# The low part of V moves from VectorE to GpSimd, by way of an f32 copy on ScalarE

## The chip, the core and the metric

The kernel runs on one core of a Trainium2 chip. The metric is the device time of one launch in microseconds (us). Five engines work side by side and wait for each other by semaphores: TensorE (PE; PEld is its weight load), VectorE (DVE), ScalarE (ACT), GpSimd (POOL) and SyncE (SP). TensorE writes its products to PSUM. In this kernel GpSimd works only on data in SBUF.

## What is computed

A graph block on 3125 nodes of 256 features: a layer norm, a graph convolution over 50000 edges, a four-layer transformer with linear attention ("mix"), and a mixture of eight experts. The change lies in the attention of the mix layers:

```python
q = softmax(split(x @ Wq) * scale, axis=-1)
k = softmax(split(x @ Wk) * scale, axis=-2)
v = split(x @ Wv)
context = einsum('bhnd,bhne->bhde', k, v)
out = einsum('bhnd,bhde->bhne', q, context)
```

All is f32 in the reference. The kernel keeps the precision by splitting an f32 operand into a high and a low fp16 part, hi = fp16(x) and lo = fp16(x - hi), and by three products, hi hi + hi lo + lo hi.

## The kernel before

The 3125 rows are 25 tiles of 125 rows; five tiles make a group, so there are 5 groups. A layer has two phases. In the first (`phase_a` on each engine) a loop over the 5 groups makes keys, queries and values and sums the context over all rows; behind it the context is turned, joined with the output weights, and the second phase (attention out, feed-forward, and the gather of edges in between) runs over the groups again. The first phase takes some 80 us of a layer, there are four layers, so 20 turns of it in all. The order of work on each engine is written out by hand, engine by engine; each engine's queue runs strictly in that order.

One turn for group n, engine by engine:

- TensorE: `k_product` (keys of group n), `context(n-1)`, `qv_product` of tiles 0 and 1, `turn_q(n-1)`, `turn_k`, then `qv_product` of tiles 2, 3, 4 with transposes between them. q and v of a tile share one bank of `TM` (q in columns 0 to 255, v in 256 to 511); there are two banks, so tile j waits until `qv_evac` says that tile j-2 has been read. The last group of a layer has no `k_product` behind it: `context` follows at once.
- ScalarE: the exponentials of the keys, `v_hi(j)` (the v half of `TM` to fp16, line 1012), `q_exp(j)` (line 1029), `q_hi` (line 1002), `kt_hi` (the turned keys to fp16, line 1035), and the high part of a slice of wb.
- VectorE: the maxima of the keys and the rescaling of the context (line 1446), then `qv(j)` for each tile: maximum of q (line 1456), low part of V (line 1457), q minus its maximum (line 1460, which signals `qv_evac`); between the tiles `q_lo` and `kt_lo` (line 1415), behind tiles 3 and 4 the sums of q (`q_sum`, line 1468) and their reciprocals.
- GpSimd: `q_norm`, five divisions of the q rows (line 462), three behind the first sums and two behind the second, then `split_b`, two operations on a slice of wb (lines 426 and 428). Behind the last group come eight gathers (line 447) and `rstd` of the next norm (line 368).

`context` needs both parts of V and of the keys. Before, it waits for `qv_evac` of all five tiles, line 1457 being ahead of line 1460 on VectorE:

```python
pe.wait_ge(S["qv_evac"], (n + 1) * TG + 1)
```

Of the kernel before, what the change touches and what calls it, by code (L numbers as in the profile page):

```python
# [23 lines left out]
ALU = mybir.AluOpType  # L24
ACT = mybir.ActivationFunctionType
# [5 lines left out]
TT = 125  # L31
TG = 5
# [38 lines left out]
def build(nc, a):  # L71
    ctx = ExitStack()
    with ctx:
# [50 lines left out]

        V0 = 11400
        V = KV[:TT, V0:V0 + TG * D].bitcast(F16).rearrange("p (s n) -> p s n", s=2)
        KE = hid32[:, 0:KC * GT].rearrange("p (c n) -> p c n", c=KC)
        KT = hid32[:TT, KC * GT:KC * GT + 2 * TG * P].bitcast(F16).rearrange(
            "p (s m j c) -> p s m j c", s=2, m=KC, j=TG)
# [82 lines left out]

        UX, U1, U2, U3 = Unit("x"), Unit("1"), Unit("2"), Unit("3")

        names = """edge_consts dst_float list_step bn_step xn_hl_hi xn_hl_lo xn_stored z_init ctx_scl fac ctx_turned k_sum consts consts0 prm0_loaded prm_loaded wa_loaded wa_used wa_step wa_split wb_loaded wb_used wb_split k_mm k_max v_hi q_max qv_mm qv_evac q_exp q_sum q_rinv q_norm q_turned q_hi q_lo ke ke_turned kt_hi kt_lo ctx_zero ctx_mm ctx_acc ctx_lo bo_loaded bo_up m_mm m_sum m_hi m_lo ao_mm ao_evac f1_mm g_hi g_lo f2_mm f2_evac eps_ready out_stored held dst_loaded cnt cnt_mm g_list list_ready consts1 bias_step oh_loc oh_done agg_mm agg_add gw_loaded zs z_turned zt t_mm t_evac t_stat bn_mv bn_b xhl_loaded xhl_used th_relu th_hi th_lo y_mm y_evac y_stat r_relu r_turned x1 x_in_loaded x_in_used x_plus mw_loaded mw_used mw_split rw_lo x_tok log_mm log rt comb cbg cb_turned ct cb_mm cb_add e1_mm eg_hi eg_lo e2_mm e_out""".split()
        S = {n: sem(n) for n in names}

        x_loaded = [sem(f"x_loaded{u}") for u in range(2)]
# [140 lines left out]
        def _(pool):  # L359
            pool.sem_inc(S["wa_used"], 1)  # L360
            pool.sem_inc(S["wb_used"], 1)
            pool.sem_inc(S["q_norm"], 1)
            pool.sem_inc(S["x_tok"], 1)

            def rstd(U, u):
# [88 lines left out]
            with pool.Fori(0, L) as l:  # L454

                def phase_a(g):
                    n = l * NG + g

                    pool.wait_ge(S["q_turned"], n * 3 + 1)
                    for j in range(TG):  # L460
                        pool.wait_ge(S["q_rinv"], 2 * n + (1 if j < 3 else 2))
                        pool.tensor_tensor(QN[:, j, :].rearrange("p (h c) -> p h c", h=HEADS),  # L462
                                           QS[:, j, :].rearrange("p (h c) -> p h c", h=HEADS),
                                           RINV[:, j, :].unsqueeze(2).to_broadcast([TT, HEADS, DH]), ALU.mult)\
                            .then_inc(S["q_norm"], 1)
                    split_b(n, g)

                phase_a(0)
                hold(pool, S["bo_loaded"], 16 * l + 16)
                pool.tensor_scalar(BO, BO, W_UP / HEADS, 0.0, ALU.mult, ALU.add).then_inc(S["bo_up"], 1)  # L470
                with pool.Fori(1, NG) as g:
                    phase_a(g)

                gathers(l * NG, range(EXTRA, 4))
                rstd(U2, l * NG)
                gathers(l * NG, range(4, RING))
                with pool.Fori(0, NG - 1) as g:
                    n = l * NG + g
                    gathers(n + 1, range(0, 4))
                    rstd(U2, n + 1)  # L480
                    gathers(n + 1, range(4, RING))
                    rstd(U1, n + NG)
                gathers(l * NG + NG, range(EXTRA))
                rstd(U1, l * NG + 2 * NG - 1)
# [46 lines left out]
        def _(pe):  # L531
# [158 lines left out]
            with pe.Fori(0, L) as l:  # L690

                pe.wait_ge(S["wa_used"], l * NG + NG + 1)
                pe.wait_ge(S["f2_evac"], l * NG * TG + 1)
                def turn_k(n, m):

                    pe.wait_ge(S["ke"], 4 * n + 2 * m + 2)
                    for j in range(TG):
                        last = pe.transpose(KTP[m][:, j, :], KE[:, m, j * TT:(j + 1) * TT], IDF[:, :])
                    last.then_inc(S["ke_turned"], 1)

                def context(n):


                    pe.wait_ge(U1.lo, 3 * (l * NG + NG) + 1)
                    pe.wait_ge(S["q_lo"], 3 * n + 1)
                    pe.wait_ge(S["qv_evac"], (n + 1) * TG + 1)
                    for m in range(KC):
                        pe.wait_ge(S["kt_lo"], KC * n + m + 3)
                        for j in range(TG):
                            for s, (x, y) in enumerate(PASSES):  # L710
                                last = pe.matmul(PT[:, m, :P], KT[:, x, m, j, :], V[:, y, j * D + m * P:j * D + (m + 1) * P],  # L711
                                                 start=(j == 0 and s == 0), stop=(j == TG - 1 and s == 2))
                        last.then_inc(S["ctx_mm"], 1)

                k_product(l, 0, l * NG)
                qv_product(l, 0, l * NG, (0,))

                u4 = l * NG + NG - 1
                qv_product(l, 0, l * NG, (1,))
                turn(U1, u4, H1, {0: (U2.lo, 3 * l * NG + 1)}, (0, 1))  # L720
                turn_k(l * NG, 0)
                qv_product(l, 0, l * NG, (2,))
                turn(U1, u4, H1, {2: (U1.lo, 3 * u4 + 2)}, (2,))
                turn_k(l * NG, 1)
                qv_product(l, 0, l * NG, (3, 4))
                with pe.Fori(1, NG) as g:
                    n = l * NG + g
                    k_product(l, g, n)
                    context(n - 1)
                    qv_product(l, g, n, (0, 1))  # L730

                    pe.wait_ge(S["ctx_acc"], KC * n + KC)
                    turn_q(n - 1, (0, 1))
                    turn_k(n, 0)
                    turn_q(n - 1, (2,))
                    qv_product(l, g, n, (2,))
                    turn_k(n, 1)
                    qv_product(l, g, n, (3, 4))
                context(l * NG + NG - 1)
                pe.wait_ge(S["ctx_acc"], KC * (l * NG + NG) + KC)  # L740

                for m in range(KC):
                    last = pe.transpose(FFP[:, 1, m * P:(m + 1) * P], CTXA[:, m, :], IDF[:, :])
                last.then_inc(S["ctx_turned"], 1)
                turn_q(l * NG + NG - 1)

                pe.wait_ge(S["ctx_lo"], 3 * l + 3)
                for m in range(KC):
                    for s, (x, y) in enumerate(PASSES):
                        last = pe.matmul(FFP[:, 0, m * D:(m + 1) * D], CTX[:, x, m, :],  # L750
                                         WAs[:, y, WO0 + m * D:WO0 + (m + 1) * D], start=(s == 0), stop=(s == 2))
                last.then_inc(S["m_mm"], 1)

                pe.wait_ge(S["m_lo"], 3 * l + 3)
                pe.wait_ge(S["wb_split"], 3 * (l * NG + NG))
                n0 = l * NG
                attention_out(l, 0, n0, (S["qv_evac"], (n0 + NG) * TG + 1), (S["qv_evac"], (n0 + NG) * TG + 1))
                turn(U2, n0, H2, {0: (U1.lo, 3 * (n0 + NG) + 1), 2: (U2.lo, 3 * n0 + 2)})
                step(l, 0, n0, (S["ao_evac"], (n0 + 1) * TG + 1), False, True)
                with pe.Fori(1, NG - 1) as g:  # L760
                    n = l * NG + g
                    step(l, g, n, (S["f2_evac"], n * TG + 1), True, True)
                n4 = n0 + NG - 1
                step(l, NG - 1, n4, (S["f2_evac"], n4 * TG + 1), True, False)
# [178 lines left out]
        def _(act):  # L943
# [62 lines left out]
            def phase_a(l, g, n, with_q):  # L1006
# [3 lines left out]
                def v_hi(j):  # L1010
                    act.wait_ge(S["qv_mm"], n * TG + j + 1)
                    act.activation(V[:, 0, j * D:(j + 1) * D], TM[:TT, j % 2, D:2 * D], ACT.Copy).then_inc(S["v_hi"], 1)

                for m in range(KC):
                    for p, (off, w) in enumerate(PARTS):
# [209 lines left out]
        def _(v):  # L1225
# [200 lines left out]
            def phase_a(l, g, n, with_q):  # L1426
# [23 lines left out]
                def qv(j):  # L1450
                    if j == 0:

                        v.wait_ge(S["q_norm"], n * TG + 1)
                    q = TM[:TT, j % 2, 0:D].rearrange("p (h c) -> p h c", h=HEADS)
                    v.wait_ge(S["v_hi"], n * TG + j + 1)
                    v.tensor_reduce(QMX[:, j, :], q, AX, ALU.max).then_inc(S["q_max"], 1)
                    v.tensor_tensor(V[:, 1, j * D:(j + 1) * D], TM[:TT, j % 2, D:2 * D], V[:, 0, j * D:(j + 1) * D],
                                    ALU.subtract)
                    v.wait_ge(S["q_max"], n * TG + j + 1)
                    v.tensor_tensor(QS[:, j, :].rearrange("p (h c) -> p h c", h=HEADS), q,  # L1460
                                    QMX[:, j, :].unsqueeze(2).to_broadcast([TT, HEADS, DH]), ALU.subtract)\
# [463 lines left out]
```

## Time and profile before

| | |
|---|---|
| median of 3 runs | 1807.98 us (1807.32 to 1813.56) |
| profiled execution | 1806.72 us |
| its span | 1805.0 us |
| TensorE matmul busy | 1523.2 us, 84% |
| VectorE busy | 1227.3 us, 68% |
| ScalarE busy | 971.4 us, 54% |
| GpSimd busy | 718.1 us, 40% |
| chain that ended last | PE 62%, DVE 14%, ACT 11%, issue 8%, POOL 3% |

The shares are means over stages with different limits. For a change inside one stage the chain of waits and the timeline of that stage say more: in a timeline row the first number is the start, the second the duration, and a bracket at the end gives the idle time of that engine ahead of it and what ended it. An operation's next start on the same engine is often earlier than its end in the row, so what an operation costs its engine is read from start to start.

### The profile page before, as it was taken

The page shows a single profiled execution, that of the slowest core. Times are in us where ns is not written, and L with a number is a line of the kernel's source. Part 1 is how long each engine was busy: PE and PEld are TensorE (multiplying, and loading weights), DVE is VectorE, ACT ScalarE, POOL GpSimd, SP SyncE. Part 2 cuts the span into 40 slices and gives each one's busy share as a digit, 9 for nine tenths or more (in the row PEclk, how much of TensorE's full clock was granted, in tenths as well). Part 3 has the DMA queues.
Part 4 walks back from the last instruction along what each step waited for, and adds up shares of the span by engine and source line. Part 5 has one row for each costly group of instructions (what it writes and reads, how often), then busy time and mean ns, then how long its engine had stood idle before and what let it go on. Part 6 is the DMA issues. An engine that isn't in the chain of part 4 may idle for free.

```text
span 1805.0 us, 41000 instructions
## 1 busy us (share of the span) xinstructions
PE 1523.2 (84%) x11587; PEld 1243.2 (69%) x11587; DVE 1227.3 (68%) x3646; ACT 971.4 (54%) x2287; POOL 718.1 (40%) x805
## 2 busy tenths in 40 slices
PE   0486899979599998959999887999898678999998
PEld 0265788866488876648888565887765566777777
DVE  6888677759677766967775796776554575555555
ACT  6664566645456664545665454555547533454444
POOL 4334666603656651356764236665431130000000
PEclk9999899999899999989999997999998758999999
DMA  5211332310133320023332012388722110000000
GB/s 118 77 31 47 86 85 80 87 27 28 55 82 85 87 78 16 28 61 88 93 87 71 12 33 68 85 76 73 71 72 63 58 57 1 15 0 14 14 15 15
DMA packets 66827, 101.14 MB, mean 56 GB/s; under 512 B 28284, under 2 KB 47762, under 8 KB 66706
## 3 DMA queue, kind: packets, MB, share of 16 engines
q0 software_dynamic: 23424, 63.99, 16.8%
q1 hardware_dynamic: 43282, 35.69, 7.6%
q8 instruction: 57, 0.93, 0.2%
q14 instruction: 64, 0.52, 0.1%
HBM read 93.24 MB, written 6.40 MB: 55 GB/s over the span
## 4 chain that ended last, share of the span: by engine, by line
PE 62%; DVE 14%; ACT 11%; issue 8%; POOL 3%; DVEq 1%; DMA 1%; ACTq 0%; SPq 0%; POOLq 0%
PE FFP L561 25%; PE TM L561 21%; PE TM L637 6%; ACT PT L961 3%; ACT FT L959 3%; PE FFP L790 2%; POOL KV L447 2%; PE PT L711 2%; PE PT L553 2%; DVE X L1509 1%; ACT HID L1023 1%; DVE ST L1514 1%; DVE HID L1415 1%; PE TM L882 1%; PE PT L613 1%
## 5 line engine op out<-in xcount | busy, mean ns | idle before, releaser
L447 POOL DMA_INDIRECT KV<-xn_hl,IDXR x488 | 470.6, 964 | 258.9 <-issue 135.5
L561 PE MATMUL FFP<-FT,WBs 128*128 (+2 forms) x1920 | 288.2, 302 | 18.5 <-DVE FT L1256 16.5
L561 PE MATMUL TM<-WBs,HID 128*125 128x256 f16 x2400 | 282.7, 276 | 11.9 <-DVE X L1509 11.8
L561 PEld LDWEIGHTS TM<-WBs,HID 128*125 128x125 f16 x2400 | 269.7, 139 | 16.4 <-issue 13.7
L561 PEld LDWEIGHTS FFP<-FT,WBs 128*128 128x128 f16 x1920 | 189.2, 99 | 96.6 <-issue 14.3
L959 ACT ACTIVATE FT<-PT,PRM 128x250 f32 (+3 forms) x240 | 133.2, 555 | 208.5 <-PE PT L553 208.5
L1072 ACT ACTIVATE HID<-FFP,PRM 128x375 f16<-128x375 f32 x320 | 168.2, 526 | 135.2 <-PE FFP L561 135.2
L1529 DVE TENSOR_TENSOR HID<-FFP,HID 128x375 f16<-128x375 f32 x320 | 147.4, 480 | 49.1 <-ACT FFP L1074 48.5
L1202 ACT ACTIVATE HID<-FFP,EB 128x375 f16<-128x375 f32 (+1 forms) x160 | 83.7, 523 | 150.6 <-PE FFP L561 150.6
L561 PE MATMUL TM<-KV,HID 128*125 128x256 f16 (+1 forms) x1200 | 154.6, 277 | 5.9 <-DVE X L1840 3.8
L1074 ACT ACTIVATE FFP<-FFP,PRM 128x375 f32<-128x375 f32 x320 | 159.5, 498 | 0.0
L561 PE MATMUL TM<-WAs,FT 128*125 128x512 f16 x600 | 143.7, 381 | 12.8 <-DVE QS L1460 12.2
L561 PEld LDWEIGHTS TM<-KV,HID 128*125 128x125 f16 x1200 | 133.3, 137 | 19.6 <-DVE X L1818 11.7
L561 PE MATMUL FFP<-FT,KV 128*128 (+2 forms) x960 | 145.7, 303 | 0.3 <-issue 0.3
L462 POOL TENSOR_TENSOR QN<-QS,RINV 125x256 f32<-125x256 f32 x100 | 59.0, 615 | 213.3 <-DVE RINV L1472 213.3
L1509 DVE SCALAR_TENSOR_TENSOR X<-TM,X 125x256 f32 (+1 forms) x200 | 83.2, 418 | 76.1 <-PE TM L583 62.3
L1818 DVE SCALAR_TENSOR_TENSOR X<-TM,Z,X 125x256 f32 (+1 forms) x200 | 92.7, 478 | 60.6 <-PE TM L561 60.5
L637 PE MATMUL TM<-KV,OH 128*125 128x256 f16 x976 | 126.7, 273 | 1.6 <-DVE OH L1392 1.6
L961 ACT ACTIVATE PT<-PT,PRM 128x250 f32<-128x250 f32 (+1 forms) x240 | 127.5, 531 | 0.0
L1256 DVE TENSOR_TENSOR FT<-PT,FT 128x500 f32 (+1 forms) x132 | 77.7, 589 | 72.2 <-ACT PT L961 71.6
L561 PEld LDWEIGHTS FFP<-FT,KV 128*128 128x128 f16 (+1 forms) x960 | 94.2, 99 | 40.9 <-issue 7.3
L1809 DVE TENSOR_TENSOR HID<-FFP,HID 128x375 f16<-128x375 f32 (+1 forms) x160 | 72.9, 477 | 69.0 <-ACT FFP L1204 68.5
(226 smaller groups left out, 2641.4 us busy)
## 6 DMA issues: line engine op xcount, KB each, us to landing
STB<-in_wb SPq DMA_DIRECT2D x20, 410.0 KB, 3.5
KV<-xn_hl,IDXR POOLq DMA_INDIRECT x488
STA<-in_wa SPq DMA_DIRECT2D x25, 205.0 KB, 2.9
WBs<-in_mw SPq DMA_DIRECT2D x5, 819.5 KB, 4.3
X<-in_x SPq DMA_DIRECT2D x5, 560.0 KB
xn_hl<-KV SPq DMA_DIRECT2D x5, 560.0 KB
QS<-in_x SPq DMA_DIRECT2D x5, 560.0 KB
out<-X SPq DMA_DIRECT2D x5, 560.0 KB
```

The costliest lines, as they stand in the source:

```text
L447: pool.indirect_dma_start(out=GAT[:, r, c, :], out_offset=None, in_=a["xn_hl"], in_offset=bass.IndirectOffsetOnAxis(ap=IDXR[:, r, 2 * c:2 ...
L561: last = pe.matmul(out, lhs(x, k), rhs(y, k), start=(k == 0 and s == 0), stop=(not more and k == chunks - 1 and s == len(PASSES) - 1))
L637: last = pe.matmul(TM[:TT, u % 2, :D], OH[:, u, c, :], GAT[:, u, c, s * D:(s + 1) * D], start=(c == 0 and s == 0), stop=(c == EC - 1 and s ...
L959: act.activation(ft(0, c, g * GT + off, w), ps, ACT.Identity, bias=bias[:, c:c + 1], scale=scale[:, c:c + 1]).then_inc(U.hi, 1)
L961: act.activation(ps, ps, ACT.Identity, bias=bias[:, c:c + 1], scale=scale[:, c:c + 1]).then_inc(U.hi, 1)
L1072: act.activation(HID[:, 0, m, off:off + w], ps, ACT.Gelu, bias=PRM[:, 8 + m:9 + m], scale=1 / W_UP).then_inc(S["g_hi"], 1)
L1074: act.activation(ps, ps, ACT.Gelu, bias=PRM[:, 8 + m:9 + m], scale=1 / W_UP).then_inc(S["g_hi"], 1)
L1202: act.activation(HID[:, 0, 2 * q + m, off:off + w], ps, ACT.Gelu, bias=EB1[:, ds(e * KC + m, 1)], scale=1 / W_UP).then_inc(S["eg_hi"], 1)
L1256: v.tensor_tensor(FT[:, 1, :, ds(g * GT + off, w)], PT[:, i % 2, 0:500].rearrange("p (c w) -> p c w", c=KC)[:, :, :w], FT[:, 0, :, ds(g * ...
L1509: v.scalar_tensor_tensor(x, TM[:TT, j % 2, :D], scale, x, ALU.mult, ALU.add).then_inc(evac, 1)
L1529: v.tensor_tensor(HID[:, 1, m, off:off + w], FFP[:, 2 * (m % 2) + p, :w], HID[:, 0, m, off:off + w], ALU.subtract).then_inc(S["g_lo"], 1)
L1818: v.scalar_tensor_tensor(xt_, TM[:TT, j % 2, :D], CB[:, :, :].rearrange("p t e -> p (t e)")[:, ds(g * (TG * E) + e + j * E, 1)], xt_, ALU. ...
```

## The change

ScalarE makes a second copy of each v tile, in f32, into a free stretch of the buffer `KV` (`VF`), right behind the fp16 copy. GpSimd subtracts the fp16 part from it and writes the low part. VectorE's subtraction from PSUM is gone. Both copies signal `v_hi`, so VectorE's `qv(j)` waits for both; `context` waits for a new semaphore `v_lo`; and ScalarE's first f32 copy of a group waits until the five `v_lo` of the group before are done.

```diff
+        VF = KV[:TT, V0 - TG * D:V0]
...
+            pool.sem_inc(S["v_lo"], 1)
...
+                    def v_lo(j):
+
+                        pool.wait_ge(S["v_hi"], 2 * (n * TG + j) + 2)
+                        pool.tensor_tensor(V[:, 1, j * D:(j + 1) * D], VF[:, j * D:(j + 1) * D],
+                                           V[:, 0, j * D:(j + 1) * D], ALU.subtract).then_inc(S["v_lo"], 1)
+
+                    for j in range(TG - 1):
+                        v_lo(j)
                     pool.wait_ge(S["q_turned"], n * 3 + 1)
                     for j in range(TG):
+                        if j == 3:
+                            v_lo(TG - 1)
                         pool.wait_ge(S["q_rinv"], 2 * n + (1 if j < 3 else 2))
...
                     pe.wait_ge(S["q_lo"], 3 * n + 1)
-                    pe.wait_ge(S["qv_evac"], (n + 1) * TG + 1)
+                    pe.wait_ge(S["v_lo"], (n + 1) * TG + 1)
...
                     act.activation(V[:, 0, j * D:(j + 1) * D], TM[:TT, j % 2, D:2 * D], ACT.Copy).then_inc(S["v_hi"], 1)
+                    if j == 0:
+                        act.wait_ge(S["v_lo"], n * TG + 1)
+                    act.activation(VF[:, j * D:(j + 1) * D], TM[:TT, j % 2, D:2 * D], ACT.Copy).then_inc(S["v_hi"], 1)
...
-                    v.wait_ge(S["v_hi"], n * TG + j + 1)
+                    v.wait_ge(S["v_hi"], 2 * (n * TG + j) + 2)
                     v.tensor_reduce(QMX[:, j, :], q, AX, ALU.max).then_inc(S["q_max"], 1)
-                    v.tensor_tensor(V[:, 1, j * D:(j + 1) * D], TM[:TT, j % 2, D:2 * D], V[:, 0, j * D:(j + 1) * D],
-                                    ALU.subtract)
```

GpSimd's queue in a turn of the first phase, before (QN is the divided q, `q_rinv` the reciprocals):

```order
L461 ISA [waits q_turned]
L462 TENSOR_TENSOR QN<-QS,RINV 125x256 [waits q_rinv] x3
L461 REGISTER_ALU
L462 TENSOR_TENSOR QN<-QS,RINV 125x256 [waits q_rinv] x2
L426 TENSOR_SCALAR STB<-STB 128x820 [waits wb_split]
```

And in the change, from v_lo of tile 3 on (line 464 is v_lo, lines 474 and 428 are the old 462 and 426):

```order
L464 TENSOR_TENSOR KV<-KV 125x256 [waits v_hi]
L469 ISA
L473 ISA [waits q_turned]
L474 TENSOR_TENSOR QN<-QS,RINV 125x256 [waits q_rinv] x3
L463 ISA
L464 TENSOR_TENSOR KV<-KV 125x256 [waits v_hi]
L473 REGISTER_ALU
L474 TENSOR_TENSOR QN<-QS,RINV 125x256 [waits q_rinv] x2
L428 TENSOR_SCALAR STB<-STB 128x820 [waits wb_split]
```

Four subtractions now stand ahead of the first three divisions and the fifth stands between them and the last two.

ScalarE's queue in the middle of a turn, from `q_hi` of the last pair (line 1002) to the v copy of tile 3 (line 1012), with `kt_hi` (line 1035) and `q_exp` (line 1029), before:

```order
L1002 ACTIVATE FT<-PT 128x2x125
L1032 REGISTER_ALU
L1035 ACTIVATE HID<-FFP 125x640
L1011 REGISTER_ALU
L1012 ACTIVATE KV<-TM 125x256
L1029 ACTIVATE QS<-QS 125x256
L1032 REGISTER_ALU
L1035 ACTIVATE HID<-FFP 125x640
```

And in the change (line 1027 is the f32 copy; 1014, 1024, 1044 and 1050 are the old 1002, 1012, 1029 and 1035):

```order
L1014 ACTIVATE FT<-PT 128x2x125
L1047 REGISTER_ALU
L1050 ACTIVATE HID<-FFP 125x640
L1023 REGISTER_ALU
L1024 ACTIVATE KV<-TM 125x256
L1027 ACTIVATE KV<-TM 125x256
L1044 ACTIVATE QS<-QS 125x256
L1047 REGISTER_ALU
L1050 ACTIVATE HID<-FFP 125x640
```

Every v copy is followed by its f32 copy, so all that stands behind it on ScalarE, the second `kt_hi` among it, has one more operation ahead.

## Rows read from the trace of the kernel before

**Rows 1.** Chain of waits, layer 1, group 2: start, us, engine, tile, line.

```profile
434.43 1.50 PE TM L561 x6
...
444.46 0.15 ACT FT L1002
```

**Rows 2.** Timeline, layer 1, group 3: start, us, engine, line, operation, out<-in.

```profile
445.92 0.40 ACT L1012 ACTIVATE KV<-TM 125x256 f16<-125x256 f32 x1
...
446.19 0.44 ACT L1029 ACTIVATE QS<-QS 125x256 f32<-125x256 f32 x1
...
446.75 0.74 ACT L1035 ACTIVATE HID<-FFP 125x640 f16<-125x640 f32 x1
...
447.51 0.38 ACT L1012 ACTIVATE KV<-TM 125x256 f16<-125x256 f32 x1
...
447.69 0.81 DVE L1415 SCALAR_TENSOR_TENSOR HID<-FFP,HID 125x640 f16<-125x640 f32 x1
...
448.10 0.69 ACT L1035 ACTIVATE HID<-FFP 125x640 f16<-125x640 f32 x1
...
448.75 0.41 DVE L1457 TENSOR_TENSOR KV<-TM,KV 125x256 f16<-125x256 f32 x1
449.08 0.41 DVE L1460 TENSOR_TENSOR QS<-TM,QMX 125x256 f32<-125x256 f32 x1
...
449.41 0.81 DVE L1415 SCALAR_TENSOR_TENSOR HID<-FFP,HID 125x640 f16<-125x640 f32 x1
...
449.63 1.50 PE L561 MATMUL TM<-WAs,FT 128*125 128x512 f16 x6 [0.32 <-DVE QS L1460]
...
452.50 1.76 POOL L462 TENSOR_TENSOR QN<-QS,RINV 125x256 f32<-125x256 f32 x3 [8.73 <-DVE RINV L1472]
...
454.18 1.84 PE L711 MATMUL PT<-KV,HID 125*128 125x128 f16 x30
```

**Rows 3.** Timeline, layer 1, end of group 0.

```profile
404.10 0.82 DVE L1415 SCALAR_TENSOR_TENSOR HID<-FFP,HID 125x640 f16<-125x640 f32 x1 [0.41 <-ACT HID L1035]
...
407.19 1.76 POOL L462 TENSOR_TENSOR QN<-QS,RINV 125x256 f32<-125x256 f32 x3 [18.71 <-DVE RINV L1472]
...
408.28 1.84 PE L711 MATMUL PT<-KV,HID 125*128 125x128 f16 x30
```

**Rows 4.** Groups of instructions: form, count | busy us, mean ns | idle before.

```profile
L462 POOL TENSOR_TENSOR QN<-QS,RINV 125x256 f32<-125x256 f32 x100 | 59.0, 615 | 213.3 <-DVE RINV L1472 213.3
L428 POOL TENSOR_TENSOR WBs<-STB,WBs 128x820 f32 x16 | 28.6, 1788 | 3.6 <-POOL STB L426 3.6
L420 POOL TENSOR_TENSOR WAs<-STA,WAs 128x410 f32 x4 | 4.0, 988 | 0.9 <-POOL STA L418 0.9
...
L961 ACT ACTIVATE PT<-PT,PRM 128x250 f32<-128x250 f32 (+1 forms) x240 | 127.5, 531 | 0.0
```

**Rows 5.** Timeline, ends of layers 1 and 3; second row from the end: granted clock 0.55.

```profile
468.76 1.85 PE L711 MATMUL PT<-KV,HID 125*128 125x128 f16 x30 [2.42 <-DVE QS L1460]
...
470.16 1.19 POOL L462 TENSOR_TENSOR QN<-QS,RINV 125x256 f32<-125x256 f32 x2 [0.70 <-DVE RINV L1472]
...
481.47 0.45 DVE L1519 BATCH_NORM_AGGREGATE MV<-ST 125x2 f32<-125x6 f32 x5
...
485.56 0.20 POOL L368 TENSOR_SCALAR VE<-MV 125x5 f32<-125x5 f32 x1
...
1082.76 3.28 PE L711 MATMUL PT<-KV,HID 125*128 125x128 f16 x30 [2.42 <-DVE QS L1460]
...
1084.00:1086.00 2.00, 2.00 (x21) 0.55 0.00 0
...
1099.99 0.20 POOL L368 TENSOR_SCALAR VE<-MV 125x5 f32<-125x5 f32 x1 [0.74 <-DVE MV L1519]
```

**Rows 6.** Timeline, layer 1, group 3: GpSimd's split and VectorE's rescaling.

```profile
442.01 1.75 POOL L428 TENSOR_TENSOR WBs<-STB,WBs 128x820 f32 x1 [0.23 <-POOL STB L426]
...
442.52 1.51 DVE L1446 TENSOR_SCALAR HID<-HID,FAC 128x128 f32<-128x128 f32 x2
```

More of the change, by code:

```diff
@@ L213, in build @@
         UX, U1, U2, U3 = Unit("x"), Unit("1"), Unit("2"), Unit("3")
-        names = """edge_consts dst_float list_step bn_step xn_hl_hi xn_hl_lo xn_stored z_init ctx_scl fac ctx_turned k_sum consts consts0 prm0_loaded prm_loaded wa_loaded wa_used wa_step wa_split wb_loaded wb_used wb_split k_mm k_max v_hi q_max qv_mm qv_evac q_exp q_sum q_rinv q_norm q_turned q_hi q_lo ke ke_turned kt_hi kt_lo ctx_zero ctx_mm ctx_acc ctx_lo bo_loaded bo_up m_mm m_sum m_hi m_lo ao_mm ao_evac f1_mm g_hi g_lo f2_mm f2_evac eps_ready out_stored held dst_loaded cnt cnt_mm g_list list_ready consts1 bias_step oh_loc oh_done agg_mm agg_add gw_loaded zs z_turned zt t_mm t_evac t_stat bn_mv bn_b xhl_loaded xhl_used th_relu th_hi th_lo y_mm y_evac y_stat r_relu r_turned x1 x_in_loaded x_in_used x_plus mw_loaded mw_used mw_split rw_lo x_tok log_mm log rt comb cbg cb_turned ct cb_mm cb_add e1_mm eg_hi eg_lo e2_mm e_out""".split()
+        names = """edge_consts dst_float list_step bn_step xn_hl_hi xn_hl_lo xn_stored z_init ctx_scl fac ctx_turned k_sum consts consts0 prm0_loaded prm_loaded wa_loaded wa_used wa_step wa_split wb_loaded wb_used wb_split k_mm k_max v_hi q_max qv_mm qv_evac v_lo q_exp q_sum q_rinv q_norm q_turned q_hi q_lo ke ke_turned kt_hi kt_lo ctx_zero ctx_mm ctx_acc ctx_lo bo_loaded bo_up m_mm m_sum m_hi m_lo ao_mm ao_evac f1_mm g_hi g_lo f2_mm f2_evac eps_ready out_stored held dst_loaded cnt cnt_mm g_list list_ready consts1 bias_step oh_loc oh_done agg_mm agg_add gw_loaded zs z_turned zt t_mm t_evac t_stat bn_mv bn_b xhl_loaded xhl_used th_relu th_hi th_lo y_mm y_evac y_stat r_relu r_turned x1 x_in_loaded x_in_used x_plus mw_loaded mw_used mw_split rw_lo x_tok log_mm log rt comb cbg cb_turned ct cb_mm cb_add e1_mm eg_hi eg_lo e2_mm e_out""".split()
         S = {n: sem(n) for n in names}
```

## Prediction

> **What bounds the kernel now.** I read the chain of waits first. Only the key/query/value stage of each layer is touched, and there the chain repeats itself once per group of five tiles; [rows 1] shows one turn. It starts with the value product of tile 4 on TensorE (434.43), runs without a gap through the next key product, the context product and the value products of tiles 0 and 1, passes to ScalarE with the q rows (444.46) and comes back to the product of tile 4 at 449.63, so a turn takes 15.20 us, and it is the same for groups 2, 3 and 4. I call the start of that product T. The timeline of that stretch [rows 2] says what stands between ScalarE and the next T: ScalarE copies v of tile 1 (445.92), and takes q_exp, q_hi and then kt_hi (446.75, 0.74 long, so done at 447.49); VectorE takes kt_lo at 447.69, then for tile 2 the maximum, the low part of V (448.75) and the subtraction (449.08); TensorE starts 0.55 after the start of that subtraction. Behind T, VectorE has kt_lo (449.41), tile 3 and the sums, and GpSimd starts the three divisions q_norm at 452.50 = T+2.87. TensorE takes the context product at 454.18 = T+4.55; it waits for nothing there.
>
> **What the subtraction costs VectorE.** In [rows 2] it holds the engine for 0.33 (448.75 to 449.08). That is 100 times 0.33, or 33 us of VectorE. But only what lies in the turn above counts.
>
> **The second copy on ScalarE.** The row after a v copy starts 0.27 later (445.92 to 446.19) [rows 2]. The f32 copy reads the same PSUM columns; I take 0.27, and as the dear end 0.40, since an f32 copy of 250 columns from PSUM takes 531 ns [rows 4] where the v copy takes 400, that is 0.13 more. Below 0.27 I see no reason for a price. The copy of tile 1 stands ahead of kt_hi: this then starts at 447.02, is done at 447.76, and kt_lo follows some 0.05 later, at 447.81 in place of 447.69. VectorE itself is no later: tile 1 waits for the second copy (done near 446.59), then has two operations and q_lo, 0.33 each, until 447.58. From kt_lo to the low part of tile 2 are 1.06; the subtraction takes that slot, at 448.87 in place of 449.08. The second copy of tile 2 is no later than the maximum (kt_hi is followed by the v copy at 447.51; with both copies it ends near 448.45, the maximum would start at 448.54). So **T comes 0.21 earlier per turn**, not 0.33 or 1.65: on this stretch ScalarE's kt_hi takes over from VectorE.
>
> **The wait that is added.** TensorE's context product waited for the subtractions of all tiles on VectorE, and now for all five v_lo of GpSimd. The order of GpSimd's queue decides this: v_lo of tile 4 stands behind the three q_norm, which wait for the sums. In the new order kt_hi for the second half is later by two copies (448.10 + 0.54 + 0.69 gives 449.33), so kt_lo starts at 449.38, that is T-0.04 where it was T-0.22; tile 3 has 0.33 less; q_norm starts at T+2.72. Three of them take 1.76 in that row, v_lo 0.62 as one q_norm does [rows 4], and TensorE starts 0.14 after a releaser's end (449.49 to 449.63 in [rows 2]). That is T+5.24 against T+4.55: **0.69 of stall per turn, with nothing on TensorE's queue to fill it**: behind the wait stand the next group's value products and transposes, and ScalarE and VectorE wait for those. Net +0.48 per turn. For v_lo the cheap end is 0.56 (256 of the 820 columns of 1788 ns), the dear end 0.69 (the line through 820 and 410 columns) [rows 4].
>
> **The first group of a layer.** Its q_norm starts at 407.19, its context product at 408.28, when the three q_norm are not even through [rows 3]. ScalarE has no gap there and VectorE's kt_lo (404.10) waits for it by 0.41, so the second copies of tiles 0, 1 and 2 count in full: +0.81, less 0.33 of VectorE. q_norm at 407.67, context at 407.67 + 1.76 + 0.62 + 0.14 = 410.19: 1.91 late. Less 0.21, T of group 1 is 1.70 late; with three more turns of 0.48, **T of group 4 is 3.14 late**.
>
> **The end of a layer.** The context product of group 4 now waits 2.42 for VectorE and starts at 468.76 = T+3.92 (T is one turn after 449.63, 464.84); it would start at T+5.24, 1.32 more. This is mostly hidden: rstd of the next norm stands on GpSimd behind q_norm, the split of wb and eight gathers, and starts at 485.56, while VectorE's moments are done at 481.92 [rows 5]. GpSimd's q_norm of tile 3 (470.16 = T+5.32) now follows v_lo, at T+5.10, since the sums are no later than that. So a layer is later by 3.14 - 0.22 = 2.92. Cover left in layer 1: 3.6 less 1.5. In the last layer it is gone already: rstd there waited 0.74 for VectorE (1099.99), so the 1.32 counts and the layer loses 3.14 + 1.32 = 4.46. Layer 0 I take with layers 1 and 2.
>
> **At nothing.** ScalarE's new wait at tile 0 asks for the five v_lo of the group before; the context product waited for the same, and the value product that feeds this copy stands behind that on TensorE. What is queued behind it (q_hi, the exponentials) therefore doesn't wait. v_lo of tiles 0 to 3 stand ahead of q_norm, but tile 3's copies end before VectorE's subtraction and sums of 1.3 begin, which cover 0.62. The split of wb, and with it SyncE's loads of wb, moves with GpSimd's q_norm, 0.22 earlier in the turn.
>
> **The sum.** 3 x 2.92 + 4.46 = 13.2 us. Against the profiled execution, 1806.72 + 13.2 = 1819.9; the median of the runs is 1.26 above that execution, so 1821. With v_lo at 0.56 and half the signal time it is 1819. With the copy at 0.40 the turn takes 0.26 more and the first group 0.5 more, 1.3 a layer; with v_lo at 0.69 as well 1.65 a layer: 1828.
>
> **Rivals.**
> *VectorE's relief wins (8%).* If v_lo of tile 4 were done before T+4.55, only the 0.21 of 16 turns would be left, 3.4 us: 1804.6. For it: the releaser ahead of T is VectorE [rows 2]. Against: without any v_lo, the three q_norm end at 452.50 + 1.76 = 454.26, already past the context product's 454.18. It decides at 0.69 of a turn. This is also how the Trainium skill would have it in "Perfetto Trace Analysis", section Optimizing Scalar/DVE Operations: where VectorE is saturated, moving work to ScalarE or even GpSimd may make sense; the rows agree that VectorE hardly idles here, but not that its busy time sets the turn.
>
> *The dear copy (17%).* f32 out of PSUM costs 0.40: 1826 to 1828, as above.
>
> *TensorE's clock (15%).* In layers 1 and 3 TensorE waits 2.42 ahead of the last context product. In layer 3 that product then takes 3.28 and not 1.85, with a granted clock of 0.55 in the two us from 1084 [rows 5]: the lower of its two levels (1.2 GHz). With a wait of 3.7 this may come in every layer. It costs 1.43 there and, as an estimate, as much again in the products behind it; less the cover of up to 2.1 that is left, 1 to 2.5 us in each of three layers: 1826.
>
> *VectorE held by GpSimd (8%).* The rescaling of the context (two operations) lasts 1.51 from 442.52 and ends just after GpSimd's split of wb (442.01 + 1.75 = 443.76) [rows 6]. With 100 more GpSimd operations it may be held by a v_lo as well; the turn gives some 0.6 of cover, since q_lo waits for ScalarE's q_hi, which now comes 0.69 later. Uncovered it would be 20 x 0.62 = 12 us on top: 1833. The Trainium skill has the rule in "SBUF — State Buffer", section Who interferes with whom: VectorE's two-port modes and GpSimd exclude each other for a whole instruction. The row of 1.51 agrees with it.
>
> *The change is idle.* That it doesn't do what it says is ruled out by the order of the instructions.
>
> **How the numbers follow.** Forecast (1817 to 1824) 52%, dear copy 17%, clock 15%, held VectorE 8%, relief 8%. The likeliest time is 1821. From 1814 to 1829 leaves out the relief, the held VectorE and some of each tail. About 0.5% (9 us) is what a measurement of this kernel can tell from no change. Faster by over that: 2%, as even the relief gives only 3.4 us. Within it, below 1817: 15% (the relief, and the forecast's low end with more cover than I see). Slower: 83%.
>
> **What would show it.** Right: the turn is 15.6 to 15.8 us; TensorE's context product waits some 0.7 for GpSimd in groups 1 to 3, 1.7 in group 0 and 3.7 in the last; v_lo takes about 0.6 and its last one ends just before that; the products of tile 4 start 0.55 after VectorE's subtraction still. Wrong: a context product that doesn't wait for GpSimd; a turn of 15.0; copies whose follower starts 0.4 later; VectorE's rescaling stretched past a v_lo; low clock in layers 0 to 2 ahead of the attention product.

## The result, and the profile after

The change makes the kernel slower: a median of 1825.87 us (1822.75 to 1829.65, 5 runs) against 1809.17 (1807.32 to 1813.89, 5 runs) for the kernel before, a ratio of 1.0091 with a 95% interval of 1.007 to 1.0113. Timed a second time beside the kernel before it gave 1.0099 (1.0068 to 1.013). The profiled execution of the change is the longest of its five, with a span of 1827.9 us against 1805.0. Chips differ (in two of the comparisons below the kernel before took 1803.55 and 1809.53), so times are compared as ratios to the kernel before on the same chip; the times that the expectations name go from about 1808 and can be off by some 5 us for that reason alone.

The page's busy times, engine by engine, after the change:

```profile
PE 1542.1 (84%) x11587; PEld 1257.3 (69%) x11587; DVE 1208.5 (66%) x3546; ACT 997.9 (55%) x2387; POOL 782.4 (43%) x905
```

VectorE has 19 us less, ScalarE 27 and GpSimd 64 more. TensorE has the same work and 19 us more busy time: its clock was lower somewhere.

The timeline of layer 1 from the middle of group 2, which answers to [rows 2]; line 464 is `v_lo`, 474 `q_norm`, 573 the products of keys, queries and values, 723 the context product, 1027 the f32 copy, 1430 `kt_lo`, 1471 the maximum of q, 1473 q minus its maximum, 430 GpSimd's split of wb, 1461 the rescaling of the context:

```profile
437.88 0.40 ACT L1024 ACTIVATE KV<-TM 125x256 f16<-125x256 f32 x1
438.14 0.41 ACT L1027 ACTIVATE KV<-TM 125x256 f32<-125x256 f32 x1
438.40 0.45 ACT L1044 ACTIVATE QS<-QS 125x256 f32<-125x256 f32 x1
...
439.75 0.82 DVE L1430 SCALAR_TENSOR_TENSOR HID<-FFP,HID 125x640 f16<-125x640 f32 x1
...
440.49 0.41 DVE L1471 TENSOR_REDUCE QMX<-TM 125x8 f32<-125x256 f32 x1
...
440.94 0.42 DVE L1473 TENSOR_TENSOR QS<-TM,QMX 125x256 f32<-125x256 f32 x1
...
441.51 1.50 PE L573 MATMUL TM<-WAs,FT 128*125 128x512 f16 x6 [0.42 <-DVE QS L1473]
...
442.85 3.37 PE L573 MATMUL FFP<-FT,WAs 128*128 x24
...
444.16 1.76 POOL L474 TENSOR_TENSOR QN<-QS,RINV 125x256 f32<-125x256 f32 x3 [1.64 <-DVE RINV L1485]
...
445.88 0.67 POOL L464 TENSOR_TENSOR KV<-KV 125x256 f16<-125x256 f32 x1
...
446.69 1.85 PE L723 MATMUL PT<-KV,HID 125*128 125x128 f16 x30 [0.47 <-POOL KV L464]
...
448.76 1.74 POOL L430 TENSOR_TENSOR WBs<-STB,WBs 128x820 f32 x1 [0.23 <-POOL STB L428]
...
449.20 1.58 DVE L1461 TENSOR_SCALAR HID<-HID,FAC 128x128 f32<-128x128 f32 x2
...
457.27 1.50 PE L573 MATMUL TM<-WAs,FT 128*125 128x512 f16 x6 [0.41 <-DVE QS L1473]
...
462.45 1.85 PE L723 MATMUL PT<-KV,HID 125*128 125x128 f16 x30 [0.48 <-POOL KV L464]
```

A turn is now 457.27 - 441.51 = 15.76 us, where [rows 1] gave 15.20. Read up from the context product at 446.69: the last `v_lo` ends at 446.55, 0.14 before it, and it began as the three divisions ended (444.16 + 1.76 = 445.92). The product stands 5.18 behind T (446.69 - 441.51); before, it stood 4.55 behind it without a wait. That is 0.63 more; the idle time in the row is 0.47, as the key product ahead of it ends at 442.85 + 3.37 = 446.22, T+4.71.

TensorE's waits for `v_lo` (us in total, times, longest), and the durations of line 464 (ns: least, median, longest):

```profile
PE PT L723 <- POOL KV L464: 24.7, 20, 3.7
```

```profile
L464 POOL TENSOR_TENSOR KV<-KV x100: 666/669/682, 94.0 to 1102.3; 125x256 f16<-125x256 f32 x100
```

All 20 context products wait: about 1.07 in group 0, 0.47 in groups 1 to 3, 3.67 in the last. The end of layer 1, which answers to [rows 5], and the granted clock (third figure from the end) of the two products there:

```profile
478.21 3.38 PE L723 MATMUL PT<-KV,HID 125*128 125x128 f16 x30 [3.67 <-POOL KV L464]
...
488.12 6.46 PE L573 MATMUL TM<-M,FT 128*125 128x256 f16 x30 [1.99 <-DVE M L1636]
...
495.85 0.44 DVE L1532 BATCH_NORM_AGGREGATE MV<-ST 125x2 f32<-125x6 f32 x5
...
496.49 0.20 POOL L370 TENSOR_SCALAR VE<-MV 125x5 f32<-125x5 f32 x1 [3.35 <-DVE MV L1532]
```

```profile
478.20:481.60 3.40, 3.38 (x30) 3.12 (x30) 0.29 (x1) 0.00 (x0) 3.17 (x4) 0.50 0.00 0
488.10:494.60 6.50, 6.46 (x30) 6.21 (x30) 2.70 (x7) 0.00 (x0) 3.83 (x5) 0.53 0.35 103
```

In the kernel before, the same two stretches:

```profile
468.80:470.60 1.80, 1.80 (x30) 1.63 (x30) 1.23 (x3) 1.05 (x2) 1.10 (x3) 1.00 0.00 0
476.60:480.20 3.60, 3.60 (x30) 3.12 (x30) 2.50 (x7) 0.00 (x0) 2.69 (x4) 1.00 0.34 90
```

After 3.67 us in which TensorE did nothing it ran at the lower of its levels (1.2 GHz): the context product takes 3.38 in place of 1.85. The attention product (line 573 on `M`) takes 6.46 here and 3.64 before, but that cannot be put down to the longer wait. In layers 0 and 3 of the kernel before it took 5.16 and 5.00 as well, and in the first experiment below, where TensorE waits only 1.58 and every last context product runs at full clock, it took 5.23, 5.06, 5.12 and 6.21. One row of each:

```profile
170.01 5.16 PE L561 MATMUL TM<-M,FT 128*125 128x256 f16 x30 [1.99 <-DVE M L1623]
```

```profile
476.60 5.06 PE L571 MATMUL TM<-M,FT 128*125 128x256 f16 x30 [1.99 <-DVE M L1634]
```

VectorE's moments end 99.57 into layer 1 (495.85 + 0.44 - 396.72), where they ended at 90.02, and `rstd`, which waited for nothing in [rows 5], waits 3.35 for them.

Laid beside each other from the start of each layer (VectorE's first row that clears a buffer; layer 1 begins at 391.90 before and at 396.72 after), in us:

| | before | after |
|---|---|---|
| context products of groups 0 to 4, layer 1 | 16.38, 31.87, 47.08, 62.28, 76.86 | 18.44, 34.20, 49.97, 65.73, 81.49 |
| last context product takes, layers 0 to 3 | 1.85, 1.85, 1.85, 3.28 | 3.22, 3.38, 3.38, 3.38 |
| `rstd` starts, layers 0 to 3 | 93.98, 93.66, 93.66, 94.09 | 97.73, 99.77, 98.31, 99.63 |
| of this, its wait for VectorE | 0, 0, 0, 0.74 | 1.23, 3.35, 1.88, 3.23 |

`rstd` is later by 3.75, 6.11, 4.65 and 5.54, together 20.05 of the 22.9 us between the spans.

### The profile page after: what moved, and what is told of

Same layout as the page of the kernel before. It is cut to its first block, busy times and chain, and to the rows that moved or that the text cites. A ratio compares the mean times of both kernels' runs of the same rounds, so it can differ in the third digit from the quotient of the medians.

```text
span 1827.9 us, 41281 instructions
## 1 busy us (share of the span) xinstructions
PE 1542.1 (84%) x11587; PEld 1257.3 (69%) x11587; DVE 1208.5 (66%) x3546; ACT 997.9 (55%) x2387; POOL 782.4 (43%) x905
## 4 chain that ended last, share of the span: by engine, by line
PE 53%; issue 16%; POOL 10%; DVE 10%; ACT 7%; DMA 1%; DVEq 1%; POOLq 1%; SPq 0%; ACTq 0%
PE FFP L573 21%; PE TM L573 18%; PE TM L649 5%; POOL KV L464 3%; POOL KV L449 2%; ACT PT L973 2%; PE FFP L802 2%; ACT FT L971 2%; POOL QN L474 2%; POOL WBs L430 2%; PE PT L565 2%; DVE X L1522 1%; DVE ST L1527 1%; PE TM L894 1%; POOL STB L428 1%
## 5 line engine op out<-in xcount | busy, mean ns | idle before, releaser
L573 PE MATMUL FFP<-FT,WBs 128*128 (+2 forms) x1920 | 289.0, 303 | 16.6 <-DVE FT L1271 15.6
L464 POOL TENSOR_TENSOR KV<-KV 125x256 f16<-125x256 f32 x100 | 67.0, 670 | 126.4 <-ACT KV L1027 126.0
```

The costliest lines, as they stand in the source:

```text
L464: pool.tensor_tensor(V[:, 1, j * D:(j + 1) * D], VF[:, j * D:(j + 1) * D], V[:, 0, j * D:(j + 1) * D], ALU.subtract).then_inc(S["v_lo"], 1)
L573: last = pe.matmul(out, lhs(x, k), rhs(y, k), start=(k == 0 and s == 0), stop=(not more and k == chunks - 1 and s == len(PASSES) - 1))
```

## The experiments

The theory: the last `v_lo` is late because it stands behind three divisions in GpSimd's queue, and the context product stalls for it. The rivals: ScalarE's second copies are what costs; GpSimd has too much to do wherever `v_lo` stands; or the wait at the layer's end costs by TensorE's clock, not by its length. Diffs are against the change or against the kernel before, as said.

**All five `v_lo` ahead of the divisions** (against the change):

```diff
-                    for j in range(TG - 1):
+                    for j in range(TG):
                         v_lo(j)
...
-                        if j == 3:
-                            v_lo(TG - 1)
```

> The change, but with the fifth v_lo of a group in GpSimd's queue ahead of the three divisions it now stands behind. Same copies on ScalarE, same subtractions on GpSimd. Theory 'queue position' (the context product is late because the last v_lo is queued behind the divisions): the second copy of tile 4 ends near T+2.2 and the sums release the divisions near T+2.65, so the last v_lo runs in between, ends near T+3.0, and no context product of groups 0 to 3 waits any more; the turn falls from 15.76 to about 15.1, and the last context product of a layer starts some 0.8 earlier than in the kernel before. Time 1804 to 1811, the same as before. Rival 'ScalarE's copies' (the extra 20 copies a layer are what costs): the turn stays above 15.5 and the time above 1817.

Measured: 1800.20 us (12 runs), ratio 0.9979 (0.9962 to 0.9996). Its timeline in layer 1 (context product in line 721, `q_norm` in 472):

```profile
451.95 0.67 POOL L464 TENSOR_TENSOR KV<-KV 125x256 f16<-125x256 f32 x1 [1.25 <-ACT KV L1025]
...
452.58 1.76 POOL L472 TENSOR_TENSOR QN<-QS,RINV 125x256 f32<-125x256 f32 x3
...
454.22 1.84 PE L721 MATMUL PT<-KV,HID 125*128 125x128 f16 x30
...
467.88 1.85 PE L721 MATMUL PT<-KV,HID 125*128 125x128 f16 x30 [1.58 <-POOL KV L464]
```

The turn is 15.13 us, and only the last product of each layer waits, 1.58. The same 100 subtractions on GpSimd and the same 100 copies on ScalarE, less VectorE's relief, cost nothing in sum when the last `v_lo` stands one row of divisions (1.76) further ahead in the queue. So neither the copies nor GpSimd's load are what makes the change slow.

**The copy alone** (against the kernel before, with VectorE's subtraction kept):

```diff
+        VF = KV[:TT, V0 - TG * D:V0]
...
                     act.activation(V[:, 0, j * D:(j + 1) * D], TM[:TT, j % 2, D:2 * D], ACT.Copy).then_inc(S["v_hi"], 1)
+                    act.activation(VF[:, j * D:(j + 1) * D], TM[:TT, j % 2, D:2 * D], ACT.Copy).then_inc(S["v_hi"], 1)
...
-                    v.wait_ge(S["v_hi"], n * TG + j + 1)
+                    v.wait_ge(S["v_hi"], 2 * (n * TG + j) + 2)
```

> The kernel before with the second copy on ScalarE alone: VectorE keeps its subtraction from PSUM, GpSimd does nothing new, nobody reads the copy, VectorE waits for it as in the change. Theory 'queue position': the copy of tile 1 delays VectorE's tile 1 by 0.27 and nothing else is added, so the turn goes from 15.20 to about 15.5; with the first groups 1.5 us a layer, 1813 to 1816. No context product waits, except the last one of a layer. Rival 'ScalarE's copies': the turn is 15.7 or more and the time 1819 or more, as in the change.

Measured: 1813.51 us (6 runs), ratio 1.0062 (1.0037 to 1.0086). Two context products of layer 1 that follow each other, and its last one:

```profile
442.76 1.84 PE L712 MATMUL PT<-KV,HID 125*128 125x128 f16 x30
...
458.24 1.84 PE L712 MATMUL PT<-KV,HID 125*128 125x128 f16 x30
...
473.10 3.10 PE L712 MATMUL PT<-KV,HID 125*128 125x128 f16 x30 [2.42 <-DVE QS L1462]
```

A turn of 15.48: the copies cost 0.28 a turn if nothing is taken from VectorE. The last context product comes 1.85 later in the layer than before (78.71 against 76.86), more than expected. The time of 1813 to 1816 that was expected was met by luck: it meant about 6 us, and 10 came, on a chip where the kernel before takes 1803.55. The wait ahead of the last context product is 2.42 as before, and yet three of the four ran below full clock (1.85, 3.10, 2.71, 2.22), where the kernel before had one. The rest of the 10 us was not traced.

**VectorE's subtraction taken away** (against the kernel before; nothing in its place, so the low part of V is not made):

```diff
-                    v.tensor_tensor(V[:, 1, j * D:(j + 1) * D], TM[:TT, j % 2, D:2 * D], V[:, 0, j * D:(j + 1) * D],
-                                    ALU.subtract)
```

> The kernel before without VectorE's subtraction: the low part of V is not computed (stale data stands in its place), no copy, no GpSimd. It shows what the relief of VectorE is worth by itself. By the prediction's 0.33 per operation, and ScalarE's kt_hi taking over: the turn 14.7. If the operation had been hiding the time that the maximum takes until the subtraction behind it can read it (0.45 from start to start in the change's trace, not 0.33): 14.85. With some 0.9 more at the end of a layer, 1798 to 1801. Rival 'VectorE's busy time sets the turn' (five operations of 0.33 are 1.65): turn 13.6 to 13.95, 1783 to 1789.

Measured: 1795.51 us (12 runs), ratio 0.9959 (0.9938 to 0.9981). The context products, and VectorE on one tile (maximum, then subtraction):

```profile
437.38 1.84 PE L711 MATMUL PT<-KV,HID 125*128 125x128 f16 x30
...
446.67 0.42 DVE L1456 TENSOR_REDUCE QMX<-TM 125x8 f32<-125x256 f32 x1
447.12 0.42 DVE L1458 TENSOR_TENSOR QS<-TM,QMX 125x256 f32<-125x256 f32 x1
...
452.23 1.84 PE L711 MATMUL PT<-KV,HID 125*128 125x128 f16 x30
```

A turn is 14.86 over the layer, 0.34 less than before. The parts add up: 15.20 + 0.28 (copies) - 0.34 (subtraction gone) = 15.14, and all five `v_lo` ahead gave 15.13. The other rows show what the subtraction was worth in one tile: from the maximum to the subtraction that needs it are 0.45, start to start. With the low part between them it was two steps of 0.33, so taking it out saves 0.21, not 0.33. The other 0.13 of the turn lies ahead of `kt_lo`, where tile 1 is shorter too.

**The last wait alone** (against the kernel before): the context product of a layer's last group also waits for a piece of ScalarE's work that ends later; nothing else changes.

```diff
+        pe.wait_ge(S["wb_split"], 3 * (l * NG + NG - 1) + 1)
         context(l * NG + NG - 1)
```

> The kernel before with one more wait and nothing else: the last context product of each layer also waits until ScalarE has split the layer's last slice of wb, which ends near T+5.0, so it starts near T+5.15 in place of T+3.92 and TensorE stands still for some 3.65 and not 2.42, as in the change. Theory 'the longer standstill lowers the clock': that product takes 3.2 to 3.4 in all four layers and not in one, the products behind it are slower too, and the time is 5 to 9 us up, 1813 to 1817. Rival 'the clock has nothing to do with this wait': the products take 1.85 in three layers, the delay of 1.25 is hidden behind GpSimd's gathers in three of four layers, and the time is up by 1 to 2 us.

Measured: 1813.34 us (10 runs), ratio 1.0054 (1.0032 to 1.0076), some 10 us where 5 to 9 were expected. The last context product of layer 2 and the granted clock from its start (third figure from the end):

```profile
779.72 3.38 PE L711 MATMUL PT<-KV,HID 125*128 125x128 f16 x30 [3.96 <-ACT WBs L948]
```

```profile
779.80:783.00 3.20, 3.20 (x30) 3.04 (x30) 0.29 (x1) 0.00 (x0) 2.98 (x4) 0.50 0.00 0
```

The wait is 3.96, that is 1.54 longer than the 2.42 of [rows 5]. All four last products met the low clock, some of them in part (3.12, 2.31, 3.38, 3.38, where full clock takes 1.85). `rstd` moved by -0.10, +1.95, +2.92 and +2.59. By its length alone the wait would cost some 1.5 in layer 3, where the cover was used up, and little elsewhere. So a longer standstill in this place costs more than its length. That the rest is TensorE's clock is read from these rows and from the mean granted clock of whole runs (median 0.9415 of these ten, 0.948 of 27 of the kernel before on the same chip); the clock by itself was not varied, and the copy alone met it more often than the kernel before with the wait unchanged.

**The last `v_lo` behind two divisions** (against the change):

```diff
-                        if j == 3:
+                        if j == 2:
                             v_lo(TG - 1)
```

> The change with its fifth v_lo one place earlier: behind two of GpSimd's divisions and not behind three. Nothing else differs. Theory 'queue position': it then ends at about T+4.46, and the context product could start at T+4.60 where it is free at T+4.55; the wait of 0.47 in groups 1 to 3 goes to nearly nothing, the turn is 15.15 to 15.25, group 0 still waits (context 17.9 after the layer's start, against 18.44 in the change and 17.22 with all v_lo ahead). 4 to 6 us above the kernel with all v_lo ahead, so within 0.3% of the kernel before. Rival 'it is the number of GpSimd's operations, not their order': the turn stays at 15.76 and the time 0.9% above the kernel before.

Measured: 1813.57 us (12 runs), ratio 1.003 (1.0011 to 1.005). Its timeline in layer 1:

```profile
442.16 1.85 PE L723 MATMUL PT<-KV,HID 125*128 125x128 f16 x30
...
455.40 1.19 POOL L474 TENSOR_TENSOR QN<-QS,RINV 125x256 f32<-125x256 f32 x2 [1.63 <-DVE RINV L1485]
...
456.55 0.67 POOL L464 TENSOR_TENSOR KV<-KV 125x256 f16<-125x256 f32 x1
...
457.36 1.85 PE L723 MATMUL PT<-KV,HID 125*128 125x128 f16 x30
```

The turn is 15.20 and the context product waits for nothing in groups 1 to 3, with nothing to spare: `v_lo` ends 0.14 before it. What still waits is the first group's product, 0.50, and the last one, 3.11. The time is what was expected, within 0.3% of the kernel before.

**The last `v_lo` behind all five divisions** (against the change):

```diff
-                        if j == 3:
-                            v_lo(TG - 1)
...
+                    v_lo(TG - 1)
                     split_b(n, g)
```

> The change with its fifth v_lo behind all five divisions. Theory 'queue position': it starts at about T+6.05, the context product at T+6.86 in place of T+5.18, so the turn is 1.68 longer, 17.4 us, group 0's context product comes 20.1 after the layer's start, and the last one waits 5.3. Four turns and the end of the layer at 1.68 each in four layers, 32 to 34 us above the change, 2.6 to 2.9% above the kernel before. Rival 'number of operations': as the change, 0.9%.

Measured: 1869.32 us (4 runs), ratio 1.0326 (1.0291 to 1.0361). Its timeline in layer 1:

```profile
445.18 2.13 PE L722 MATMUL PT<-KV,HID 125*128 125x128 f16 x30 [2.15 <-POOL KV L464]
...
460.09 1.76 POOL L472 TENSOR_TENSOR QN<-QS,RINV 125x256 f32<-125x256 f32 x3 [1.64 <-DVE RINV L1484]
...
462.35 1.19 POOL L472 TENSOR_TENSOR QN<-QS,RINV 125x256 f32<-125x256 f32 x2 [0.50 <-DVE RINV L1484]
463.50 0.67 POOL L464 TENSOR_TENSOR KV<-KV 125x256 f16<-125x256 f32 x1
464.30 1.85 PE L722 MATMUL PT<-KV,HID 125*128 125x128 f16 x30 [2.16 <-POOL KV L464]
...
481.76 1.85 PE L722 MATMUL PT<-KV,HID 125*128 125x128 f16 x30 [2.16 <-POOL KV L464]
```

A turn is 481.76 - 464.30 = 17.46. Here `v_lo` inherits the wait of the second divisions (0.50) too. The ratio is above the 1.026 to 1.029 that was expected: 44 us above the change, not 32 to 34. In 5 of the 16 turns a context product in the middle of a layer met the low clock as well (2.13 at 445.18), and those turns took 19.1 (464.30 - 445.18 = 19.12), which is some 8 us in sum. The four places make a scale, with everything else equal:

| last `v_lo` stands behind | turn, us | ratio to before |
|---|---|---|
| no division | 15.13 | 0.9979 |
| two | 15.20 | 1.003 |
| three (the change) | 15.76 | 1.0091 and 1.0099 |
| five | 17.46, some 19.1 | 1.0326 |

**The change again**, beside the last three:

> The change itself once more, beside the others on one chip: turn 15.76, the last context product of each layer waits 3.67, 0.7 to 1.1% above the kernel before. The context product behind that wait at the lower clock in three or four layers.

Measured: 1825.29 us (6 runs), ratio 1.0099. TensorE's waits for `v_lo`:

```profile
PE PT L723 <- POOL KV L464: 24.6, 20, 3.7
```

The waits are the same to 0.1 us, the clock behind them is not: the last context products took 2.96, 1.85, 3.38 and 3.15, so that of layer 1 ran at full clock this time. `rstd` was later than before by 2.57, 3.48, 5.98 and 3.55, together 15.6, with a span 15.5 longer.

**A version that is faster than both**: as the first experiment, and tile 1 keeps VectorE's subtraction from PSUM, so that ScalarE has no f32 copy ahead of the first `kt_hi`; the counts that the waits ask for, not shown, go down to match.

```diff
-                    for j in range(TG):
+                    for j in (0, 2, 3, 4):
                         v_lo(j)
...
-                    act.activation(VF[:, j * D:(j + 1) * D], TM[:TT, j % 2, D:2 * D], ACT.Copy).then_inc(S["v_hi"], 1)
+                    if j != 1:
+                        act.activation(VF[:, j * D:(j + 1) * D], TM[:TT, j % 2, D:2 * D], ACT.Copy).then_inc(S["v_hi"], 1)
...
+                    if j == 1:
+                        v.tensor_tensor(V[:, 1, j * D:(j + 1) * D], TM[:TT, j % 2, D:2 * D], V[:, 0, j * D:(j + 1) * D],
+                                        ALU.subtract)
```

> A version meant to beat both: all v_lo of GpSimd ahead of the divisions, and tile 1 handled as in the kernel before (low part by VectorE from PSUM, no f32 copy), since tile 1's copy is the one that stands ahead of kt_hi on ScalarE. Theory: of the turn's 15.13 with all v_lo ahead, the copy of tile 1 makes some 0.15 to 0.25 (kt_hi starts 0.27 earlier, but VectorE has an operation more ahead of kt_lo): turn 14.95 to 15.0, 2 to 3 us below the kernel with all v_lo ahead, 0.3 to 0.4% below the kernel before. Rival 'ScalarE's order doesn't matter any more': turn 15.13 or above.

Measured: 1800.94 us (12 runs), ratio 0.9962 (0.9945 to 0.9978). Two of its context products:

```profile
437.15 1.84 PE L721 MATMUL PT<-KV,HID 125*128 125x128 f16 x30
...
452.14 1.84 PE L721 MATMUL PT<-KV,HID 125*128 125x128 f16 x30
```

A turn of 15.00, the shortest of the versions that compute everything. Its ratio is better than that of the first experiment (0.9979), but the two intervals overlap and the chips differ; that it beats the kernel before is shown, by how much it beats the first experiment is not.

## Why the prediction was right, and where it was wrong

The direction and the mechanism were right, the size was short: 13.2 us were forecast, 16.7 (1825.87 - 1809.17) came, and the second comparison gave 15.8. The likeliest case's own range ended at 1824.

- **The stall behind `q_norm`: right.** 0.69 a turn was worked out; the change's turn less that of the first experiment is 15.76 - 15.13 = 0.63. The scale of queue places shows the cause. The sign that was named, an idle time of some 0.7 in the row, came out as 0.47, as the key product ahead ends later in the turn. `v_lo` takes 669 ns (0.62 taken, 0.56 to 0.69 as ends), and 0.14 from its end to TensorE was right.
- **VectorE's relief: mis-sized.** "T comes 0.21 earlier per turn" was measured as 0.07 (15.20 to 15.13). The step let the subtraction of q take the slot of the low part, 1.06 after kt_lo began. In the rows after, kt_lo begins at 439.75 and the subtraction at 440.94, which is 1.19: the subtraction needs the maximum just made (the kernel has VectorE wait for the semaphore `q_max` that the maximum signals), and without an independent operation between them VectorE waits for its own result. That is 0.13 of the 0.14 missing. The Trainium skill ("Perfetto Trace Analysis", Optimizing Scalar/DVE Operations) says that the write-acknowledgement half of an instruction's latency overlaps with the next instruction. The rows agree in kind for independent neighbours (0.33 apart at a duration of 0.41, an overlap of 0.08), and for a dependent pair with its wait nothing overlaps (0.45 at 0.41).
- **The second copy: right.** 0.27 was taken; in the rows after, the follower starts 0.26 later. The dear copy is out. Its 531 ns [rows 4] were also a mean over several shapes, of which the commonest of 250 columns takes 562.
- **The first group: nearly right in sum, not in its parts.** 1.91 forecast, 18.44 - 16.38 = 2.06 measured. With all `v_lo` ahead this product waits for nothing and stands at 17.23, so 0.85 is the copies' and 1.21 the wait's; the row shows 1.07 idle where some 1.7 was named.
- **The turn and the last context product: right within 0.2.** +0.48 forecast, +0.56 measured; for the last context product 3.14 + 1.32 = 4.46 against 81.49 - 76.86 = 4.63, its wait 3.7 against 3.67.
- **The end of a layer: the step that failed.** 2.92 for layers 0 to 2 and 4.46 for layer 3 held for GpSimd's queue: `rstd` less its wait for VectorE is 2.5, 2.8 and 2.8 later in layers 0 to 2. But "this is mostly hidden" did not hold beside it. The sum took full clock there and left the low one to a rival at 15%, as if it were one or the other. It came on top, in all four layers of the first profile and in three of four in the second, and with it a sign that was named for being wrong, low clock in layers 0 to 2 ahead of the attention product. The waits for VectorE went from 0.74 in all to 9.69 (1.23 + 3.35 + 1.88 + 3.23), and to 4.89 in the second profile. The rival's time, 1826, is the one that came. The last-wait experiment shows that a longer standstill alone is enough to cost more than its length. The rows that gave it away were there before: layer 3, 3.28 behind a wait of 2.42 [rows 5], and layer 0, which was taken with layers 1 and 2 and had a cover of 2.0 (moments done at 176.89, `rstd` at 178.90) where layer 1 had 3.6, its attention product having taken 5.16. So the cover was too large in one layer even with no change, and in layer 1 of the second profile, where the context product ran at full clock and the attention product took 5.23, `rstd` still waited 0.50.
- **VectorE held by GpSimd: did not come.** The rescaling takes 1.58 (1.51 in [rows 6]) and ends, as before, just behind GpSimd's split (448.76 + 1.74 = 450.50 against 450.78). No rescaling ran at the same time as a `v_lo` (the next begins at 451.08), so the case that the rival needs did not arise; what VectorE did beside a `v_lo` was not stretched (`kt_lo` 0.82, as in [rows 3]).
- **The relief wins: no**, in the change; it does once the last `v_lo` stands ahead of the divisions, 0.2% net.

## What to carry to other kernels

Before work moves to an engine with time to spare, write down what stands ahead of it in that engine's queue when its result is wanted: here one subtraction's place among five divisions decided between 0.2% faster and 3.3% slower, while with its place ahead of them its 0.67 us on the new engine cost nothing. Taking an operation away gives back only what it does not cover: check whether its neighbours depend on each other. And where a change lengthens a standstill of TensorE, sum the product right behind it at the lower clock as well (here 3.2 to 3.4 for 1.85), in addition to the wait, not instead of it.

## What was not expected of the hardware

Two neighbouring operations on VectorE of 125x256 from PSUM start 0.33 apart if independent and 0.45 apart if the second reads the first one's result. The low clock behind a standstill differs between executions and layers with the same waits. Of the last context products, by the idle time ahead of them, these took more than the 1.85 of full clock:

| idle time, us | kernels | at the low clock, in part or whole |
|---|---|---|
| 1.58 | all five ahead; tile 1 on VectorE | 0 of 8 |
| 2.01 | VectorE's subtraction taken away | 2 of 4 |
| 2.42 | the kernel before; the copy alone | 1 of 4; 3 of 4 |
| 3.11 | behind two | 2 of 4 |
| 3.67 | the change, two executions | 4 of 4; 3 of 4 |
| 3.96 | the last wait alone | 4 of 4 |
| 5.36 | behind five | 4 of 4 |

The attention product some 8 to 10 us behind does not follow this order: behind its own wait of about 2 us it took 5.00 to 6.21 in all eight layers of the two kernels with 1.58, and 3.64 to 6.46 in the change. What decides it between these was not tried and stays open.
